# A LoRA product with a gated residual: loads of 128 partitions by one row strip in place of 32 partitions by four, and VectorE's setup behind the first chunk

## What was changed

Each of the four loads of a piece takes one c in place of one q: all 128 partitions with one strip of 512 columns each, in place of 32 partitions with four strips each. The bytes, the number of loads and what lies where in the raw buffer stay the same. `prepare_lengths` and `prepare_band` are called behind the transposes, remainders and first sum of the first chunk in place of ahead of them.

```diff
-    LOAD_INC = 16 * QUADS
-
-    x_v = x.rearrange("n (z c b) (q i) -> n z q b c i", z=ZS, b=BLK, q=QUADS)
-    w_v = weight.rearrange("a (m z c b) (q i) -> a m z q b c i", m=CHUNKS, z=ZS, b=BLK, q=QUADS)
+    LOAD_INC = 16 * ZS
+
+    x_v = x.rearrange("n (z c b) (q i) -> n z c q b i", z=ZS, b=BLK, q=QUADS)
+    w_v = weight.rearrange("a (m z c b) (q i) -> a m z c q b i", m=CHUNKS, z=ZS, b=BLK, q=QUADS)
...
-                for q in range(QUADS):
-                    sp.dma_start(raw[s % RAWS][BLK * q:BLK * (q + 1)],
-                                 source[:, q].rearrange("n b c i -> (n b) c i")).then_inc(raw_loaded[s % RAWS], 16)
+                for c in range(ZS):
+                    sp.dma_start(raw[s % RAWS][:, c, :],
+                                 source[c]).then_inc(raw_loaded[s % RAWS], 16)
 
             def load_x(b, z):
-                load(("x", b, z), x_v[bass.ds(b, 1), z])
+                load(("x", b, z), [x_v[bass.ds(b, 1), z, c].rearrange("n q b i -> (n q) b i") for c in range(ZS)])
 
             def load_w(n, c, z, adapter):
-                load(("w", n, c, z), w_v[bass.ds(adapter, 1), PAIRS * (n % PAIRS) + c, z])
+                load(("w", n, c, z), [w_v[bass.ds(adapter, 1), PAIRS * (n % PAIRS) + c, z, e].rearrange(
+                    "n q b i -> (n q) b i") for e in range(ZS)])
...
-            prepare_lengths()
-            prepare_band()
             for z in range(ZS):
                 turn_x(0, z)
                 turn_w(0, 0, z)
             for u in range(4):
                 lo_plain_x(0, u)
             make_s1(0)
+            prepare_lengths()
+            prepare_band()
```

## The program it belongs to

```python
# x: (8, 512, 2048) f32; weight: (16, 2048, 2048) f32; one adapter per batch
w = weight[adapter_ids]                                  # (8, 2048, 2048)
x = x + jnp.einsum('bsi,boi->bso', x, w)
mask = (jnp.arange(2048)[None, :] < length[:, None])     # first `length` columns
y = jnp.einsum('bet,bt->be', x, mask) / length[:, None]  # masked mean of each row
yc = conv1d(y, conv_w, padding=2)                        # 5 taps along the 512 rows
return x + x * sigmoid(yc)[:, :, None]
```

## Where the time went without the edit

| what | value |
|---|---|
| time, median of 3 runs | 1519.27 us (1516.53 to 1520.31) |
| the profiled execution's own time | 1520.14 us |
| its span; granted TensorE clock | 1518.3 us; 0.968 |
| TensorE matmul (PE) busy | 1356.5 us, 89% |
| VectorE (DVE) busy | 1117.4 us, 74% |
| GpSimd (POOL) busy | 833.0 us, 55% |
| ScalarE (ACT) busy | 590.1 us, 39% |
| DMA, mean over the span | 155 GB/s |
| setup on VectorE (L294 to L323), from the timeline | from 5.61 to 13.84 us |
| last transpose of the first chunk, from the chain of waits | ends at 44.99 us |

### Its profile

One profiled execution on the slowest core, in us unless ns is written; L12 is line 12 of the kernel. 1 busy time (PEld: TensorE's weight loads), 2 busy tenths in 40 slices (PEclk: granted clock), 3 DMA queues, 4 the chain that ended last, 5 costly groups with the idle time before them and its releaser, 6 DMA issues.

```text
span 1518.3 us, 16297 instructions
## 1 busy us (share of the span) xinstructions
PE 1356.5 (89%) x5808; PEld 1106.4 (73%) x5808; DVE 1117.4 (74%) x859; ACT 590.1 (39%) x714; POOL 833.0 (55%) x320
## 2 busy tenths in 40 slices
PE   0779998899989998899997999889988999989995
PEld 0658876788777887678876888668876788767884
DVE  5984877858887598866888578884877858887552
ACT  0433325433344343433344333443334533354333
POOL 0746456564647456563764647646456554647461
PEclk9989999899999999999999999999999999999998
DMA  9575576756855866848569566685586666865602
GB/s 203 118 205 111 111 168 179 208 126 131 176 178 166 181 131 133 238 126 189 112 139 249 138 140 138 169 240 119 122 176 179 189 138 131 175 183 151 139 1 111
DMA packets 109939, 235.97 MB, mean 155 GB/s; under 512 B 11554, under 2 KB 11554, under 8 KB 109858
## 3 DMA queue, kind: packets, MB, share of 16 engines
q1 hardware_dynamic: 100866, 201.37, 58.4%
q10 hardware_dynamic: 8992, 33.56, 5.9%
HBM read 201.33 MB, written 33.55 MB: 155 GB/s over the span
## 4 chain that ended last, share of the span: by engine, by line
PE 45%; DVE 23%; DMA 12%; issue 9%; POOL 6%; SPq 2%; ACT 1%; DVEq 1%; ACTq 0%
PE psum L814 8%; PE psum L823 8%; PE psum L816 8%; PE psum L858 7%; PE psum L852 7%; PE psum L850 7%; DMA raw<-weight 7%; POOL ring_lo L760 6%; DVE wblk L400 4%; DVE x L428 3%; DMA raw<-x 3%; DVE ring_lo L395 3%; DVE xs L374 2%; DVE wcl L328 2%; SPq L234 2%
## 5 line engine op out<-in xcount | busy, mean ns | idle before, releaser
L760 POOL TENSOR_TENSOR ring_lo<-wcl,ring_hi 128x1024 fp32r<-128x1024 f32 x128 | 334.0, 2622 | 493.8 <-ACT ring_hi L583 493.8
L760 POOL TENSOR_TENSOR ring_lo<-wblk,ring_hi 128x1024 fp32r<-128x1024 f32 x160 | 433.5, 2719 | 163.9 <-ACT ring_hi L583 163.9
L814 PE MATMUL psum<-ring_hi,xc_hi 128*128 128x512 f32 x1024 | 409.7, 400 | 81.8 <-DVE xc_lo L362 46.2
L583 ACT CAST ring_hi<-wblk 128x1024 fp32r<-128x1024 f32 x224 | 235.5, 1054 | 521.3 <-PE psum L823 239.4
L816 PE MATMUL psum<-ring_hi,xc_lo 128*128 128x512 f32 x1024 | 407.1, 398 | 0.0
L850 PE MATMUL psum<-ring_hi,xs 128*128 128x512 f32 x896 | 355.4, 397 | 0.0
L852 PE MATMUL psum<-ring_hi,xs 128*128 128x512 f32 x896 | 354.6, 396 | 0.0
L328 DVE STREAM_TRANSPOSE wblk<-raw 128x1024 f32<-128x1024 f32 x128 | 156.4, 1222 | 211.1 <-DMA raw<-weight 125.8
L858 PE MATMUL psum<-ring_lo,xs 128*128 128x512 f32 x896 | 248.3, 400 | 49.9 <-DVE ring_lo L395 47.2
L814 PEld LDWEIGHTS psum<-ring_hi,xc_hi 128*128 128x128 f32 x1024 | 197.2, 193 | 130.2 <-ACT ring_hi L583 46.9
L428 DVE TENSOR_TENSOR x<-psum,x 128x1024 f32<-128x1024 f32 x144 | 173.6, 1214 | 134.3 <-PE psum L858 117.6
(11 more groups left out here) (44 smaller groups left out, 625.0 us busy)
## 6 DMA issues: line engine op xcount, KB each, us to landing
raw<-weight SPq DMA_DIRECT2D x512, 256.0 KB, 8.3
raw<-x SPq DMA_DIRECT2D x128, 256.0 KB, 8.3
x<-x SPq DMA_DIRECT2D x32, 1024.0 KB, 6.5
out<-x ACTq DMA_DIRECT2D x32, 1024.0 KB, 4.3
ids<-adapter_ids SPq DMA_DIRECT2D x1, 0.0 KB
len_i<-lengths ACTq DMA_DIRECT2D x1, 4.0 KB, 2.6
taps<-conv_w ACTq DMA_DIRECT2D x1, 2.5 KB, 4.4
```

Of the source, the lines that this page charges most:

```text
L583: nc.scalar.copy(ring_hi[:, g % RING, :], unit_source(u)).then_inc(hi_ready, 1)
L760: nc.gpsimd.tensor_tensor(ring_lo[:, g % RING, :], unit_source(u), ring_hi[:, g % RING, :].bitcast(F32), ALU.subtract).then_inc(lo_pool, 1)
L814: nc.tensor.matmul(acc, xc_hi[:, 2 * w + k, rows], hi, start=first(t) and k == 0, stop=False, skip_group_check=True)
```

## Expected

Loads on four engines were taken to bound the kernel throughout: 1,790 us for pieces, 90 each for residual loads and stores, and 80 of work at the end gave 2,050 us, range 1,450 to 2,350.

## On the chip

Change in run time: +30.9%.

The changed kernel takes 1988.45 us (median of 4 runs, 1986.86 to 1991.3) against 1519.41 us before: a ratio of 1.309, 95% interval 1.307 to 1.312. It is 469 us slower.

The account below looks back on a forecast made before the run.

Parts of the forecast that it names:

- outermost count: At every load: 32 rows outermost filled all 16 engines, 4 column groups would fill four; likeliest, chance of slower 0.61.
- both cases: Whole kernel: loads on four engines, 2,050 us, or loads keeping 16 engines, 1,470 us; chances slower 0.61, faster 0.33.
- the pieces of x and the weight: The 640 loads of 256 KB, 167.8 MB, on four engines at 94 GB/s: 1,790 us.
- residual loads and stores: Residual traffic, 33.6 MB each way at the store queue's 16-engine pace: adds 90 us each.
- 80 us of work behind the last piece: End of the kernel: 80 us of work remain behind the last transposed piece, at 1437.9 us before the change.
- The rate of one engine: Taken from q10, 33.56 MB in 5.9% of 16 engines' span: 23.4 GB/s for one engine, 94 for four.
- about 3,100 us: Whole kernel if packets stay as slow as q1's, 140 ns for 2 KB; held unlikely, as those crowd into 32 partitions.
- loads setting the end throughout: Whole kernel: the terms were simply added to 2,050 us, with loads the limit all the time.
- keeps the packets: At the loads: the change was said to keep bytes, packets and the number of loads.
- The moved setup: Setup of 8.2 us, put in front of the second chunk: alone worth only a few us either way.
- the other side: Loads keep 16 engines and come near 375 GB/s, first products some 13 us earlier: 1,470 us; chance of faster 0.33.
- The passages between batches: Seven passages from batch to batch, if loads keep 16 engines: about 6 us saved in each.

## Afterwards

### Why the prediction was right

**The cause: each load runs on 4 of 16 DMA engines.** The prediction took it as likeliest that a load is spread over the engines by its outermost count, 32 before and 4 after, had no row for it, and gave "slower" a chance of 0.61. The measured time came from just this. With the same 256 KB to the same partitions, and only the source written as 2, 4, 8 or 16 groups, the kernel took 3572.6, 1988.5, 1574.5 and 1518.2 us, and stretches of pure loading ran at 51, 102, 204 and 277 GB/s: 16 groups take away the whole loss of 469 us, with all else as in the changed kernel. The small packets per load were 2, 4, 8 and 16. The Trainium skill, "DMA: Bandwidth & Descriptors" ("Why a DMA increments its semaphore by 16 and not by 1"), says that the number of engines is the largest up to 16 that divides the slowest dimension of both sides, and that each engine used posts one completion; the four packet counts agree with both. They would also fit a plain "as many as the outermost count": no count was tried that tells the two apart.

**How much the hit is worth.** The range, 1,450 to 2,350 us, was laid over both cases and would have held almost any outcome. What can be judged is the point: 2,050 us forecast, 1,988 measured, a sum of 1,790 us for the pieces of x and the weight, 90 us each for residual loads and stores, and 80 us of work behind the last piece.

**The rate of one engine was mis-sized.** The prediction took 23.4 GB/s from the store queue, so 94 GB/s for four and 1,790 us for the pieces' 167.8 MB. Measured were 102 GB/s (25.6 each), which gives 1,640 us. It also held about 3,100 us unlikely, the time at the old pace of 140 ns for 2 KB, because the old packets crowd into 32 partitions. That was right, but the reason is the smaller part: by the rates in pure loading, 2 KB took 150 ns with 16 engines writing 32 partitions (218 GB/s), 118 ns with 16 writing 128 (277 GB/s), and 80 ns with only four at work.

**The other terms were too small, and the two errors partly cancelled.** With 1,640 us for the pieces, the 180 us for residual loads and stores and the 80 us behind the last piece make 1,900, and 1,988 were measured: 150 us too much and some 90 too little leave the miss of 62 us, which is luck. The 80 us are right: the last transpose ends at 1908.5 us of a span of 1987.3. The packet records of the changed kernel's trace place the 90. For 53 us in all, in nine stretches, no load was moving: the prediction had loads setting the end throughout, but one such stretch in each batch (4 to 9 us) falls behind some 10 us in which VectorE waits for TensorE and frees no raw buffer. TensorE was busy all through these eight, at a granted clock of 1.00, so its lower mean clock (0.875 in place of 0.968) did not lengthen them; the ninth, of 13 us, lies in the first batch, with VectorE and not TensorE busy throughout. About 30 us more are residual loads and stores, which cost the pieces some 210 us in place of 180 (an estimate: the time in which loads moved, less 1,640). The few that are left are the start and rounding.

**Packets were not all kept.** The prediction said that the change keeps the packets; the small ones that end a load fell by 7,680, 12 for each load. Those of data stayed.

**The moved setup was under-priced.** The prediction said that alone it is worth a few us either way. With the setup moved and the old loads the kernel took 1532.0 us against 1522.7, ratio 1.0074 (1.0046 to 1.0101), some 9 to 11 us: five of its small operations stretched from 0.17 to over 2 us beside GpSimd's, and the second chunk's transposes started 11 us later (80.98 against 69.57 us). It is about 2% of the loss.

**The gain of the other side was priced too high.** 1,470 us were given for 16 engines with 128 partitions. With 16 groups, and the setup moved, the kernel took 1518.2 us, ratio 0.997 (0.9954 to 0.9986). The loads did get faster, 277 against 218 GB/s in a stretch of pure loading, not the store queue's 375; the first chunk was in 8 us earlier, not 13. The setup took back all of that and not 5 us: the second chunk's first transpose started at 73.83 us, 4 us later than before. The passages between batches were to save 6 us each, 42 in all. In the first of them TensorE worked 28.15 of 35 us in place of 27.12, with the engines at 254 in place of 241 GB/s; VectorE's idle time for weights fell only from 125.8 to 105.1 us in the whole kernel, and that for x rose from 9.1 to 20.1. Dividing the two ratios, the faster loads are worth about 1%, an estimate; they were not run without the moved setup.

### What to carry to other kernels

Write a load so that its outermost dimension, on the HBM side too, counts 16 or a multiple of it (16 and 32 filled all 16 engines here); 128 partitions on the SBUF side do not help when the source's first dimension that cannot be merged is 4. In a profile, a stretch of pure loading with a DMA share that stands at a quarter or an eighth, and small packets that fall by a whole number for each load, tell it at once. Issues that take long are then the queue's backlog and not a cost of the issue: the same 256 KB took 0.54 us to issue with 16 groups, 2.3 with 4 and 4.9 with 2 (medians). And a queue that bounds most of a kernel need not bound all of it: look for the stretches in which it stands still before you divide bytes by its rate.

### What the runs showed of the hardware

One engine with 2 KB packets gives 25.5 GB/s whether 2, 4 or 8 of them work (51, 102, 204 GB/s at shares of 0.13, 0.26 and 0.53), but 16 of them give 277 GB/s at a share of 1.06, 17.3 each. Eight engines writing 128 partitions (204 GB/s) came near what 16 gave in the kernel before with loads of 32 partitions:

```profile
5.00:42.00 37.00, 0.00 (x0) 0.00 (x0) 23.69 (x41) 1.04 (x1) 0.00 (x0) 1.00 1.04 218
```

The Trainium skill, "SBUF — State Buffer" ("Door 1: The DMA port swizzle"), gives 32 neighbouring partitions 8 of the 16 ports and, as the limit for long transfers, about 218 GB/s, and 128 partitions all 16 ports and twice as much. The first figure is that of the row above; for 128 partitions the 277 GB/s of 16 engines stay far below the second. Whether the ports set the rate before was not tried by itself.
